# The loops over groups of edges in a graph network kernel, written out

## The edit

A helper `run_all` emits all groups with Python integers as group numbers, and nine calls of `run_tiles` in the edge stages become calls of it. No work of an engine, no buffer and no order of instructions within a group is changed; the loops' branches, the register arithmetic behind waits and addresses, and GpSimd's extra counter increments are gone, and the program holds every group's instructions once each. All other stages keep their loops.

```diff
+def run_all(n, unroll, body):
+
+    for k in range(n):
+        body(k, k % unroll)
...
-    run_tiles(pool, GROUPS, 2, half)
+    run_all(GROUPS, 2, half)
...
-            run_tiles(act, GROUPS - 1, 2, group)
+            run_all(GROUPS - 1, 2, group)
...
-            run_tiles(pe, GROUPS - 1, 2, group)
+            run_all(GROUPS - 1, 2, group)
...
-            run_tiles(dve, GROUPS - 1, 2, group)
+            run_all(GROUPS - 1, 2, group)
...
-            run_tiles(pool, SCORED_GROUPS, 2, gather)
+            run_all(SCORED_GROUPS, 2, gather)
...
-            run_tiles(sp, SCORED_GROUPS, 2, load)
+            run_all(SCORED_GROUPS, 2, load)
...
-            run_tiles(act, last_group - 2, 2, group)
+            run_all(last_group - 2, 2, group)
...
-            run_tiles(pe, last_group, 2, group)
+            run_all(last_group, 2, group)
...
-            run_tiles(dve, last_group, 2, group)
+            run_all(last_group, 2, group)
```

## What the kernel has to compute

```python
# convolution: w is made per edge by a small network, xg is a gathered row
h = silu(edge_scalars @ fc_w1 * (1.0 / sqrt(8))) * 1.679
w = h @ fc_w2 * (1.0 / sqrt(64))
xg0, xg1 = y0[edge_src], y1[edge_src]
mids = concat([w_a * xg0 * ea0, w_b * sum_c(xg1 * ea1), (w_c * xg0) * ea1, (w_d * ea0) * xg1])
agg = segment_sum(mids, edge_dst, n)
...
# attention, twice
h = (x @ W).reshape(n, 4, 64)
e = leaky_relu(a_s[src] + a_d[dst], 0.2)
m = segment_max(e, dst)
ex = exp(e - m[dst])
out = segment_sum(h[src] * (ex / segment_sum(ex, dst)[dst]), dst) + b
```

## Baseline

| What | Value |
|---|---|
| median of three runs | 4744.11 us |
| the profiled execution's own time | 4742.57 us |
| its span | 4740.7 us |
| TensorE (PE) matmul busy | 3423.8 us, 72% |
| VectorE (DVE) busy | 3078.1 us, 65% |
| ScalarE (ACT) busy | 2504.3 us, 53% |
| GpSimd (POOL) busy | 2992.2 us, 63% |
| bytes moved by DMA | 539.24 MB |
| mean granted clock of TensorE | 0.825 |

### Profiler output for the unedited kernel

How to read it: one execution, slowest core, us unless ns; L and a number is a source line. 1 busy time by engine, 2 the same in 40 slices (tenths; PEclk the granted TensorE clock), 3 DMA queues, 4 the chain that set the end, 5 groups by cost and what they waited for, 6 DMA issues and landing times. The chain is left out here.

```text
span 4740.7 us, 101691 instructions
## 1 busy us (share of the span) xinstructions
PE 3423.8 (72%) x21623; PEld 2625.1 (55%) x21623; DVE 3078.1 (65%) x7561; ACT 2504.3 (53%) x7826; POOL 2992.2 (63%) x3072
## 2 busy tenths in 40 slices
PE   1699999999999997556666666666366666666660
PEld 0488888888888876444444444443244444444440
DVE  4877777777777765556555565558565555655569
ACT  1587887888788852244444444444244444444442
POOL 2166666666666630377777777765677777777746
PEclk7899999999999998777776777778677777777775
DMA  3322222222222222355455555442454555555525
GB/s 108 125 84 83 83 83 84 82 84 82 83 84 83 84 74 86 115 150 139 132 133 139 139 138 135 132 114 82 137 143 129 139 140 138 139 133 134 139 80 159
DMA packets 386755, 539.24 MB, mean 114 GB/s; under 512 B 199134, under 2 KB 273305, under 8 KB 386548
## 3 DMA queue, kind: packets, MB, share of 16 engines
q0 software_dynamic: 136768, 380.16, 28.6%
q1 hardware_dynamic: 242760, 150.76, 11.6%
q10 hardware_dynamic: 7020, 6.40, 0.4%
HBM read 489.95 MB, written 41.38 MB: 112 GB/s over the span
## 5 line engine op out<-in xcount | busy, mean ns | idle before, releaser
L1119 POOL DMA_INDIRECT arena<-h_rows,idx x1856 | 1869.9, 1007 | 823.1 <-issue 530.9
L1289 PE MATMUL ps<-arena,z 128*128 128x264 f32 x3712 | 1391.8, 516 | 318.2 <-DVE arena L1398 312.9
L709 ACT ACTIVATE arena<-arena 128x128 f32<-128x128 f32 x3712 | 1133.2, 389 | 235.7 <-DVE arena L803 235.7
L634 POOL DMA_INDIRECT arena<-y_rows,idx x928 | 881.8, 950 | 574.9 <-DVE arena L819 351.2
L1289 PEld LDWEIGHTS ps<-arena,z 128*128 128x128 f32 x3712 | 837.4, 248 | 576.7 <-issue 400.9
L765 PEld LDWEIGHTS ps<-arena 128*128 128x128 f32 x5568 | 768.8, 192 | 48.1
L765 PE MATMUL ps<-arena 128*128 128x128 f32 x5568 | 772.2, 275 | 0.0
L1186 ACT ACTIVATE z<-iota,dst_x 128x128 f32<-128x128 f32 x1856 | 642.5, 393 | 94.3 <-ACT z L1194 2.8
L1398 DVE TENSOR_TENSOR arena<-arena,z 128x520 f32<-128x520 f32 x928 | 638.7, 688 | 69.6 <-issue 69.4
L1406 DVE TENSOR_TENSOR z<-ps,z 128x264 f32 x928 | 400.6, 432 | 384.6 <-PE ps L1289 345.7
L762 PE MATMUL ps<-arena 128*128 128x256 f32 x1856 | 602.4, 406 | 16.2 <-ACT arena L709 16.2
(11 more groups left out here) (230 smaller groups left out, 3260.9 us busy)
## 6 DMA issues: line engine op xcount, KB each, us to landing
z<-lo_rows SPq DMA_DIRECT2D x116, 512.0 KB
arena<-h_rows,idx POOLq DMA_INDIRECT x1856
arena<-y_rows,idx POOLq DMA_INDIRECT x928, 2.7
z<-z SPq DMA_DIRECT2D x928, 6.0 KB
z<-seg_rows SPq DMA_DIRECT2D x232, 64.0 KB
h_rows<-arena SPq DMA_DIRECT2D x98, 132.0 KB, 1.7
arena<-h_rows SPq DMA_DIRECT2D x98, 132.0 KB, 2.2
res_rows<-z SPq DMA_DIRECT2D x98, 128.0 KB, 1.7
```

Of the source, the lines that this page charges most:

```text
L634: pool.indirect_dma_start(out=s.ring[:, r, 0:width], out_offset=None, in_=table, in_offset=bass.IndirectOffsetOnAxis(ap=s.idx[:, u, n:n + ...
L709: last = nc.scalar.activation(sel[:, b, k, c, :], eq[:, b, k, :], ACT.Copy, scale=s.edge_x[:, c, slot])
L1119: pool.indirect_dma_start(out=ring[:, u * SCORED + n, :], out_offset=None, in_=h_rows, in_offset=bass.IndirectOffsetOnAxis(ap=s.idx[:, u, ...
L1289: last = t.matmul(ps[:, bank[q % 4], 0:ROW], sel[:, q % SELS, k, :], ring[:, u * SCORED + 2 * q + k, :], start=(k == 0), stop=(k == 1))
```

## On the chip

The kernel now needs 0.54% less time.

The kernel with the loops written out took 4721.99 us (median; 4713.17 to 4729.64) beside 4748.83 us for the kernel before: 26.8 us less between the two medians, and a ratio of 0.9946 with a 95% interval of 0.9936 to 0.9956. The 4748.83 us are the median of ten executions; the forecast started from 4744.11 us, the median of three of them.

A forecast was written before the change was run, and what follows sets the result against it. TensorE was taken to set the pace in the convolution and GpSimd's gathers in the attention layers. From 4744 us, 2 for the convolution and 2 for stage ends came off and 3 for collisions were added: 4743 us, range 4715 to 4768.

The forecast's parts named there:

- What bounds the stages: Convolution and attention layers: TensorE sets the pace of the first, with 2 us to gain, GpSimd that of the second.
- The 2 us expected from stage ends: At the ends of stages: about 2 us less.
- GpSimd's own loops cost nothing: GpSimd's gathers in the attention layers: neither branches nor extra increments lengthen the gap, never over 0.3 us; 0 us gained.
- Instruction loading does no harm: Whole program: the queue moves several times 1.48 MB, but written-out stretches show no gap for it.
- The 3 us that it added for chance collisions: Longer program: 3 us added to the forecast time for chance collisions.
- VectorE, ScalarE and SyncE get shorter queues, but GpSimd waits for none of them: Attention layers: the other engines' shorter queues give GpSimd's gathers nothing, 0 us.
- 0 us for 56 groups: GpSimd's gathers in the attention layers: 56 groups at 42 us each stay as they are.
- The forecast's rival: Attention layers: all 1,728 looped gathers take 1.28 us, 60 us less, 4684 us; faster by over 0.2% had chance 0.17.

## Review

### Why the prediction was right in range and wrong in its reason

The forecast was 4743 us, no change that can be measured, with a range of 4715 to 4768 us. The measured 4721.99 us lies inside the range, but the kernel is faster, by 27 us (ratio 0.9946, interval 0.9936 to 0.9956), which had been given a chance of 0.17. That it lies inside is the width of the range and so luck: no term of the sum stood for what made the kernel faster.

**What bounds the stages: right.** The forecast had TensorE setting the pace of the convolution with 2 us to gain. It was already at its rate: 100.00 us busy of 100 before and after, and the stages up to the first attention gather gave 0.7 us. GpSimd sets the pace of the attention layers: the gain in the span, 23.4 us, is but for 0.4 us the 23.0 us by which its 1,856 gathers became shorter. The 2 us expected from stage ends did not come: between the layers the time grew by 0.6 us, and after the last gather it fell by 0.1 us.

**GpSimd's own loops cost nothing: right.** With its loops alone written out the kernel took 1.0007 times the time before (0.9997 to 1.0016).

**Instruction loading does no harm: right.** It rose from 1.91 to 4.87 MB, and GpSimd's longest gap between gathers stayed at 0.3 us. The kernel before had a second instruction queue of 0.43 MB, which the forecast's 1.48 MB left out. The 3 us that it added for chance collisions pointed the wrong way: the time that gathers lost to VectorE's operations fell.

**The step that failed:** "VectorE, ScalarE and SyncE get shorter queues, but GpSimd waits for none of them", and so 0 us for 56 groups. No counter of theirs holds GpSimd up between the gathers of a layer, where its gap is 0.30 us throughout, but VectorE holds it up inside its own instruction. A gather that has VectorE multiplying two SBUF operands 0.1 us after its start ends 0.82 us after that product does, so it takes up to 1.48 us in place of 0.95. Meetings with operations of VectorE made up some 116 us of the gathers' time before, and 93 us after. The term that was put at 0 measured 23 us. (It was also counted over 56 groups; GpSimd's loops in the attention layers hold 26 of 29 groups in each layer, 52 groups and 1,664 gathers, where the forecast has 56 and 1,728. At 0 us a group this changes nothing.)

**The main cause, shown:** the hardware loops of VectorE and TensorE in the attention layers shifted VectorE's operations in time, to places where they met more gathers. With VectorE's attention loop alone written out the kernel gained 12.5 us, with TensorE's as well 30.6 us and gathers as short as in the changed kernel (995 ns). Putting 26 delays of 2.8 us back on VectorE alone, at the turns of the former loop, took 15 us away again, with the gathers at 1,003 ns. And with VectorE's longest product on two SBUF operands, the one that scales the gathered rows, reading its second operand from PSUM the kernel before took 4674.57 us, 70 us less, with gathers of 968 ns: so much of the time was this collision.

**The forecast's rival pointed at the right quantity.** It worked out that gathers at the 1.28 us of the second layer's last group would save 60 us, over twice what came, and set that aside since the first layer's last group took 1.32. Both groups had constants on GpSimd, so the difference had another source than loops; the time above 945 ns was 2.4 us in the first of them and 1.1 us in the second. The spread in gathers of one and the same instruction, 0.94 to 1.48 us, was in the profile; the forecast went by their mean alone.

**What stays open.** That the written-out loops meet fewer gathers is measured, not derived. The sum over a group of 32 gathers of what lies above 945 ns was under 1.4 us in 4 of 54 groups before and in 23 of 54 after (the first two groups of each layer left out), otherwise 1.4 to 2.9 us, so the changed kernel falls into a quiet order of the two engines more often. With VectorE's loop alone written out it was 15 groups, with TensorE's as well 24, with the delays put back 10. Why a kernel falls into that order, and why it leaves it again, was not found. Nor is it known by what TensorE's loop acted: where it was kept and VectorE's written out, the profile shows no gap at its turns, and the granted clock moved with the time, from 0.825 to 0.836 with VectorE's loop alone written out, to 0.839 with both, and back to 0.827 with the delays put back. The clock is not needed for shorter gathers, though: with the exponentials in PSUM and all loops kept it was 0.828, and the kernel took 70 us less. With PSUM exponentials the gain of writing out was still 22.4 us, while no more than 8 had been expected; by its profile other operations of VectorE, the bf16 comparison above all, then cost less, 7.6 us in place of 29.5.

### What to carry to other kernels

An engine whose waits are all met in time can still be slowed inside its instructions; look at the spread of one instruction's durations, and set the long ones beside what VectorE runs when they start. Where indirect DMAs issued by GpSimd set the pace, keep VectorE's long operations at one SBUF operand, with the other in PSUM: that gave 70 us here, and writing loops out gave 27 us by moving such collisions. Loop turns on engines with slack cost nothing by themselves (VectorE's 67 us of gaps here were off the path) and matter only by what they shift, so write out only the loops that are shown to matter, two of nine here. And before "issue" is read as the cost of a loop, look at the same line in a kernel without the loop: there most of TensorE's 400.9 us had a name, VectorE's product.

### What the runs showed of the hardware

- A gather that has a VectorE product of two SBUF operands running 0.10 us after its start ends 0.82 us after that product's end (0.81 to 0.83 in the 320 long ones); the product is not lengthened (687 ns in the mean when it started during a gather, 692 otherwise). With one operand in PSUM the gather keeps its 0.95 us.
- The same 0.82 us holds behind the bf16 comparison of an SBUF tile with a column (78 cases, median). The Trainium skill, page "SBUF — State Buffer", section "Who interferes with whom", counts `tensor_scalar` among the operations that can enter a 2-port mode and then contend; the trace agrees that this one lengthens gathers, though no view shows the mode that it ran in.
- A turn of the loop left VectorE idle for 2.8 us ahead of its next product (67.3 us in 24 gaps), while GpSimd's gap between gathers stayed at 0.30 us with and without a loop.
